# Cross-attention and feed-forward: the score guard with unpadded keys in 64-row matmuls, placed behind the scores

**Profiler page.** How to read it: one execution, slowest core, us unless ns; L and a number is a source line. 1 busy time by engine, 2 the same in 40 slices (tenths; PEclk the granted TensorE clock), 3 DMA queues, 4 the chain that set the end, 5 groups by cost and what they waited for, 6 DMA issues and landing times. The chain is left out here.

```text
span 1904.4 us, 23852 instructions
## 1 busy us (share of the span) xinstructions
PE 1818.6 (95%) x8720; PEld 1432.7 (75%) x8720; DVE 1326.8 (70%) x1944; ACT 1151.4 (60%) x1735; POOL 954.3 (50%) x732
## 2 busy tenths in 40 slices
PE   6789999999999999999999999986999999999999
PEld 5567777777777777777777777765777778878877
DVE  5567677677676676776776766656768868868855
ACT  4376776776776767767767767664544544544542
POOL 2246666566566566666666666661232332332322
PEclk9899999999999999999999999998999999999999
DMA  8700101311201211012032011032111211211101
GB/s 271 247 21 10 61 29 46 95 40 51 67 18 51 80 49 62 29 40 68 27 97 67 18 51 40 13 128 89 45 45 45 89 45 45 81 52 45 67 23 45
DMA packets 89093, 118.42 MB, mean 62 GB/s; under 512 B 24592, under 2 KB 37264, under 8 KB 88976
## 3 DMA queue, kind: packets, MB, share of 16 engines
q1 hardware_dynamic: 84368, 108.49, 17.8%
q10 hardware_dynamic: 4608, 8.39, 1.2%
HBM read 74.40 MB, written 41.94 MB: 61 GB/s over the span
## 5 line engine op out<-in xcount | busy, mean ns | idle before, releaser
L762 POOL TENSOR_TENSOR e_l<-e,e_h 128x512 fp32r<-128x512 f32 x256 | 342.7, 1359 | 425.3 <-ACT e_h L695 425.3
L824 DVE TENSOR_REDUCE nmax<-pg 128x8 f32<-128x1024 f32 x128 | 156.3, 1221 | 238.4 <-PE pg L567 238.2
L49 PE MATMUL pq<-x_h,wq_h 128*128 128x512 f32 x512 | 215.2, 420 | 23.4 <-DVE x_l L813 23.4
L49 PE MATMUL py<-wo_h,o_h 128*128 128x512 f32 x500 | 205.3, 411 | 4.9 <-POOL o_l L766 4.9
L51 PE MATMUL pq<-x_h,wq_l 128*128 128x512 f32 x512 | 201.7, 394 | 0.0
L50 PE MATMUL pq<-x_l,wq_h 128*128 128x512 f32 x512 | 201.4, 393 | 0.0
L50 PE MATMUL py<-wo_l,o_h 128*128 128x512 f32 x500 | 198.2, 396 | 0.0
L51 PE MATMUL py<-wo_h,o_l 128*128 128x512 f32 x500 | 198.1, 396 | 0.0
L766 POOL TENSOR_TENSOR o_l<-o,o_h 128x512 fp32r<-128x512 f32 x128 | 165.6, 1294 | 22.6 <-ACT o_h L711 22.6
L779 POOL TENSOR_TENSOR xr<-stage,xr 128x512 f32<-128x512 f32 x124 | 159.7, 1288 | 22.4 <-ACT stage L717 22.3
L49 PEld LDWEIGHTS pq<-x_h,wq_h 128*128 128x128 f32 x512 | 96.4, 188 | 87.0 <-issue 65.6
(11 more groups left out here) (198 smaller groups left out, 4782.7 us busy)
## 6 DMA issues: line engine op xcount, KB each, us to landing
rows<-in_x_dram SPq DMA_DIRECT2D x16, 1024.0 KB, 5.8
xr<-in_x_dram SPq DMA_DIRECT2D x64, 256.0 KB, 2.8
x_scratch<-xr SPq DMA_DIRECT2D x64, 256.0 KB, 2.0
out_dram<-res SPq DMA_DIRECT2D x15, 1024.0 KB, 5.1
x<-x_scratch SPq DMA_DIRECT2D x12, 1024.0 KB, 7.6
rows<-x_scratch SPq DMA_DIRECT2D x4, 1024.0 KB, 7.9
wraw<-in_L_xattn_Wk_dram SPq DMA_DIRECT2D x2, 1024.0 KB, 9.3
wraw<-in_L_xattn_Wv_dram SPq DMA_DIRECT2D x2, 1024.0 KB, 8.0
```

Source lines behind the costliest of these rows:

```text
L49: nc.tensor.matmul(out, w_h, x_h, start=first, stop=False)
L762: nc.gpsimd.tensor_tensor(e_l[:, h, :], e32[:, h, :], e_h[:, h, :], ALU.subtract).then_inc(el_done, 1)
L824: nc.vector.tensor_reduce(nmax[:, :, at:at + 2], pg[:, :, :].rearrange("p i (j h k) -> p (i j) h k", j=TT // 2, h=2), axis=AX.X, op=ALU.ma ...
```

**Timings so far.**

| what | before |
|---|---|
| time, median of 3 | 1909.94 us (1909.59 to 1910.62) |
| the profiled execution: its time, its span | 1906.17 us, 1904.4 us |
| TensorE busy, share of the span | 1818.6 us, 95% |
| VectorE busy | 1326.8 us, 70% |
| ScalarE busy | 1151.4 us, 60% |
| GpSimd busy | 954.3 us, 50% |
| mean granted clock of TensorE | 0.99 |

**Computes.**

```python
h = layernorm(x)
q, k, v = h @ Wq + bq, ctx @ Wk + bk, ctx @ Wv + bv     # split into 16 heads of 64
a = softmax(where(mask, q @ k.T / 8, -inf))             # 128 keys
x = x + (a @ v) @ Wo + bo
h = layernorm(x)                                        # then the feed-forward part
x = x + sigmoid(mix_r(h) @ W_r.T) * (relu(mix_k(h) @ W_k.T)**2 @ W_v.T)
```

**Change tried.** The guard of a pair becomes eight matmuls, each of 64 rows and 128 columns, from the unpadded keys `k_h`: for each of four blocks of 128 tokens, one for each head, with the two heads in different banks. It is placed right behind the scores of step s and works for pair s + 2. `kg`, its loads and its zeroing are gone. VectorE's maximum reads the banks in the new order.

```diff
-        kg = in_wraw("kg", 0, [P, PAIRS, 2, KEYS])
...
-                for half in range(2):
-                    load_kg(0, half)
...
                 def guard(u):
                     n, p = place(u)
                     if opens_batch(p, n):
-                        pe.wait_ge(kg_in[p // (PAIRS // 2)], 16 * KG * (n // TPB + 1))
-                    if u == 0:
-                        pe.wait_ge(kg_set, 1)
-                    else:
+                        pe.wait_ge(k_in[p // (PAIRS // 2)], 16 * KK * (n // TPB + 1))
+                    if u:
                         pe.wait_ge(max_done, u)
                     pe.wait_ge(qh_done, u + 1)
                     for j in range(TT):
-                        last = nc.tensor.matmul(pg[:, j // 2, j % 2 * 256:j % 2 * 256 + 256], q_h[:, u % QRING, j * P:(j + 1) * P],
-                                                kg[:, p, :, :].rearrange("p h k -> p (h k)"), start=True, stop=True)
+                        w = slice(j * P, (j + 1) * P)
+                        for h in range(2):
+                            r = slice(h * DH, (h + 1) * DH)
+                            last = nc.tensor.matmul(pg[:, h, w], q_h[r, u % QRING, w], k_h[r, p, :], start=True, stop=True)
                     last.then_inc(g_mm, 1)
...
                     if 0 <= s < UNITS:
                         scores(s)
+                    u = s + AHEAD - 1
+                    if 0 <= u < UNITS:
+                        before = maxima_group(s - 1)
+                        if before is not None:
+                            pe.wait_ge(maxt_done, before + 1)
+                        if u % PAIRS == PAIRS - 1 and u // PAIRS < TILES - 1:
+                            pe.wait_ge(xl_done, DC * (u // PAIRS + 1) + 2)
+                        guard(u)
                     if s + AHEAD < UNITS:
                         query(s + AHEAD)
...
-                    if s + AHEAD < UNITS:
-                        if g is not None:
-                            pe.wait_ge(maxt_done, g + 1)
-                        if turn:
-                            pe.wait_ge(xl_done, DC * (T + 1) + 2)
-                        guard(s + AHEAD)
...
-                nc.vector.memset(kg[0:DH, :, 1, :].bitcast(F32), 0.0)
-                nc.vector.memset(kg[DH:P, :, 0, :].bitcast(F32), 0.0).then_inc(kg_set, 1)
...
-                    nc.vector.tensor_reduce(nmax[:, :, at:at + 2], pg[:, :, :].rearrange("p i (j h k) -> p (i j) h k", j=TT // 2, h=2),
-                                            axis=AX.X, op=ALU.max, negate=True).then_inc(max_done, 1)
+                    nc.vector.tensor_reduce(nmax[:, :, at:at + 2].rearrange("p j h -> p h j"),
+                                            pg[:, :, :].rearrange("p h (j k) -> p h j k", j=TT), axis=AX.X, op=ALU.max, negate=True).then_inc(max_done, 1)
```

More of the change, by code:

```diff
@@ L387, in part2 @@
         next_in = sem("next_in")
-        kg_in, k_in, v_in = ([sem(f"{n}{i}") for i in range(2)] for n in ("kg_in", "k_in", "v_in"))
-        pick_set, kg_set, v_set = sem("pick_set"), sem("kg_set"), sem("v_set")
+        k_in, v_in = ([sem(f"{n}{i}") for i in range(2)] for n in ("k_in", "v_in"))
+        pick_set, v_set = sem("pick_set"), sem("v_set")
         xr_in, x1_out = [sem(f"xr_in{j}") for j in range(TT)], [sem(f"x1_out{j}") for j in range(TT)]
@@ L404, in part2 @@
         HALF = [slice(0, PAIRS // 2), slice(PAIRS // 2, PAIRS)]
-        KG, KK, VV = 2, 2, 4
+        KK, VV = 2, 4
         x_banks_first = [px[:, 0, :], px[:, 1, :], py[:, :], psc[:, 0, :]]
@@ L438, in _ @@
             def _(sp):
[L439 to L445, removed]
                 def load_k(b, half):
                     for part, to in (("k_h", k_h), ("k_l", k_l)):
-                        sp.dma_start(to[:, HALF[half], :].bitcast(F32), key_slice(part, b, slice(0, P), half)).then_inc(k_in[half], 16)
+                        sp.dma_start(to[:, HALF[half], :].bitcast(F32),
+                                     d[part][:, HALF[half], bass.ts(b, KEYS)]).then_inc(k_in[half], 16)
                 def load_v(b, half):
@@ L499, in _ @@
                         load_xr(output_of(freed)[0] + 1, output_of(freed)[2])
-                    if last_of_batch and p == 1:
-                        sp.wait_ge(g_mm, PAIRS * T + PAIRS // 2)
-                        load_kg(b + 1, 0)
                     if last_of_batch and p == 4:
@@ L509, in _ @@
                         load_x(T + 2)
-                    if last_of_batch and p == 5:
-                        sp.wait_ge(g_mm, PAIRS * T + PAIRS)
-                        load_kg(b + 1, 1)
                     if p == 0 and T > 0 and T % TPB == 0 and T < TILES:
@@ L580, in scores @@
                         pe.wait_ge(m_in, 16 * (s // GROUP + 1))
-                    if opens_batch(p, T):
-                        pe.wait_ge(k_in[p // (PAIRS // 2)], 16 * KK * (T // TPB + 1))
                     if s:
```

**Outcome.** New time over old: 1.0192, so slower.

The kernel after takes 1945.24 us (median of 6 runs, 1943.54 to 1947.7) against 1908.89 us before in the same comparison: ratio 1.0192, 95% interval [1.0179, 1.0205], so 36 us slower.

The account below looks back on a forecast made before the run. The prediction took TensorE to bound the kernel where the change acts: 114 steps saving 0.11 us make 12 us, taken as 10 us for possible weight-load delays, giving 1900 us, range 1893 to 1932 us.

Parts of the forecast that it names:

- TensorE's share: Guard in each attention step: four pairs of 128-column matmuls take 0.35 us instead of 0.46 us, 0.11 us less.
- the sum: Whole kernel: 114 steps x 0.11 us = 12 us less, taken as 10 us because weight loads may hold the pairs.
- The strongest counter-case: Guard on TensorE: short matmuls don't overlap, eight cost 0.70 us, 0.24 more per step; about 1941 us; slower had chance 0.26.
- so 1.65 us of slack covers it: VectorE's division to the values: maxima start up to 1.13 us later and push the division, within 1.65 us of slack.
- off the path: Everything besides TensorE's guard work, such as VectorE's later maxima and division, was claimed not to lengthen the kernel.
- The start: Kernel start: dropped key loads and their zeroing matter only there; no size given.
- The turns: The 14 changes of tile: TensorE waits for x_l anyway, 17.8 us in all, and saves nothing there.

**Why the prediction was wrong.**

The forecast was 1900 us, 0.5% faster; the kernel took 1945.24 us, 1.9% slower. The main cause is on VectorE and GpSimd, not in the new matmuls: behind the scores, the guard's maximum comes between the values and the division that the next values wait for, and so the division's middle product falls into GpSimd's subtraction for e_l (the low part of the exponentials). The product went from 0.69 to 1.34 us on average. With only that subtraction cut to one column, the kernel after took 1900.41 us; the same cut in the kernel before changed nothing (1909.17 against 1907.94 us).

- **TensorE's share: right in kind, somewhat too large.** The prediction said that four pairs of short matmuls at 0.088 us take 0.11 us less per step than four of 256 columns. In the profile a pair takes about 0.10 us, and the eight matmuls and the switch behind them take 0.49 us, where the four and their switch took 0.56. With the maximum shortened, so that VectorE held nothing up, the plain steps were 0.08 to 0.10 us shorter than before. The kernel then took 1897.04 us, 12 us less than before, the size of the sum; in part that is luck, for the steps of the 14 middle tiles give 7.9 us of it, while the first scores start 2.1 us sooner and the first tile takes 1.0 us longer.
- **The strongest counter-case: it fell.** It had the eight short matmuls run one by one, 0.70 us a step, and came to 1941 us, close to the 1945.24 us measured, but for another reason. With the new form alone, in the old place, the kernel took 1902.33 us; with the new place alone, in the old form, 1948.14 us. The Trainium skill ("TensorEngine Tiling (Array Packing)", section "Key Properties") says that different tiles of the array can load and multiply in parallel; the group of eight in 0.56 us agrees.
- **The step that failed: "so 1.65 us of slack covers it".** The prediction took the delay of the division as at most the scores' 1.13 us and set it against 1.65 us between the division's end and the values. The start was indeed only 0.84 us later (3.22 against 2.38 us behind the values' last matmul). But the division itself did not keep its length. Its middle product began 0.21 us after GpSimd's subtraction instead of 0.63 us ahead of it, and took 1.63 instead of 0.69 us. 0.84 and 0.94 make 1.78 us, 0.13 us more than the slack. Once the values wait, 0.06 us pass from the division's end to their first matmul (700.74 to 700.80 us), and the second follows 0.33 us behind it instead of 0.23. Together that is 0.29 us, and the third and seventh steps of a tile lose 0.3 us each. The prediction read the slack in the chain as if moving its parts could not change their lengths.
- **The slack was read in one step only.** The prediction had a step of about 8.7 us 128 times, but a middle tile before had steps of 8.73 to 10.48 us, and their slack ran from 1.32 us in the first step to 2.89 us in the fifth. The eighth step, with 2.11 us, met the same 1.78 us of delay and lost nothing. The first step of each tile follows 3.8 us of layer norm statistics on VectorE. It went from 8.73 to 10.28 us, the largest part of the loss. With the statistics shortened it took 9.03 us and the kernel 1927.23 us, 18 us less than after. It needs the collision too: with the old matmuls in the new place, the product came just ahead of the second half of the subtraction in five tiles, and there the first step took 9.1 us, with all of its statistics.
- **What had been off the path became a loop.** Values, scores, guard, maximum, division and the next values now follow one another. In the kernel after, one pass from the values' start at 700.80 us to the division's end at 709.75 us is 8.95 us, and the steps that it binds take 9.03 us, where TensorE alone needs 8.65. Without the collision the pass would be 8.95 less 0.94, 8.0 us (an estimate), so TensorE would bound these steps again; with the subtraction cut to one column they took 8.65 us, and the first tile's second to fourth steps, which have less TensorE work, 8.1 us. Before, the maximum ran while ScalarE still made the inverse that the division waits for.
- **The start.** The prediction left it out as small. The first scores did start 3.7 us sooner (97.53 against 101.25 us), but the first tile then took 10.8 us longer, as its steps have little TensorE work to hide the loop behind.
- **The turns: right but for the fifth step.** The prediction had TensorE wait for x_l there in any case. That wait is in the sixth step of a tile, which stayed at about 10.47 us. The fifth, in which x is transposed, went from 10.48 to 10.62 us: the transposes into the query's bank waited for q_l, the low part of the query, which VectorE makes behind the late division. With the shortened maximum the fifth step took 10.39 us.

How far the loss of a step in the middle tiles comes from the delay and how far from the collision can't be split, since they work together: with the maximum shortened or the subtraction cut, the loss is gone.

**What to carry to other kernels.**

Where an operation is moved on a busy engine, what it triggers on the others moves too: list each consumer's place in its engine's order, and check that the shifted operations don't come to lie beside a GpSimd instruction when they read two SBUF tiles. Take the slack of a chain in every kind of step, also the one behind the occasional long work, and not in the step that happens to be on the screen. And separate form from place: here the form was worth 7 us in the old place, and the new place cost 39 us with the old form.

**What was not expected of the hardware.**

- VectorE's 128x512 product of two SBUF tiles takes 0.69 us alone and up to 1.84 us if GpSimd has just begun a subtraction of 128x512; where it began 0.03 us earlier, it took 0.69 us and GpSimd waited (3.06 us for the pair instead of 2.54). GpSimd pays in the other order as well: its pair of subtractions took 2.98 us beside a product of 1.63 us, against 2.56 us undisturbed.
- Eight 64-row matmuls of 128 columns, two at a time, take about 0.1 us a pair: (0.56 less 0.27 for the last one) / 3. The same eight save 0.07 us from the values to the query behind the scores, but 0.02 us ahead of them.
- The waits in the records of TensorE's matmuls understate the loss: those on the last product of the division grew by 20 us (5.7 to 26.1), where the steps of the 16 tiles became 41 us longer. A 512-column matmul's record lasts 0.39 us and the next starts after 0.23 us, so a wait's first part lies under the record of the matmul ahead. The weight loads, whose records last 0.19 us, show 42 us more (8.0 to 49.6), and the spacing of the same matmul from step to step shows the loss whole.
